# First mixture in pairs of images, and another order of squares, splits and copies at the end of the attention

## The diff under test

A chunk of the first mixture becomes two hidden blocks of one expert for two of the four images (256 slots); a unit of four chunks is two experts of one pair of images. The first pair of a group goes through all eight experts before the second. Each pair has its own region of rows, and the gathers of a pair wait for its own rows alone. GELU is issued as two instructions of 256 columns a chunk, each with its own bias column, and the rows leave by two instructions a unit. `BACK0` and `BACK1` get other ticks; the last five loads of weights follow the rows of the last pair. At the end of the attention, four squares stand together after the second root, a high copy follows each copy of the attention, three squares instead of four come after those, and one low split moves behind the first residual add.

```diff
--- before.py
+++ after.py
...
@@ -263,6 +263,15 @@
         CHUNKS = G * E0 * HC
 
         pair_rows = [y_rows[1][1][0:E1 * P, :], y_rows[2][0][0:E1 * P, :]]
+        PAIR = L0.SPU // 2
+        pair_rows0 = [[rows[0:E0 * PAIR, :] for rows in of] for of in (
+            (y_rows[0][0], y_rows[0][1]), (y_rows[2][1], y_rows[1][1]))]
+
+        def unit0(t):
+            u, st = divmod(t, 2)
+            g, u = divmod(u, 2 * E0)
+            q, e = divmod(u, E0)
+            return g, q, e, st
 
         def with_ticks(mixture, others):
             order = []
@@ -274,14 +283,14 @@
         for b in range(IMG):
             first_others[5 + 4 * b] = [(FIRST_AFTER[b], 1)]
         first_others |= {2: [("gates", 0)], 19: [("gates", 1)], 1: [("hots", 1)]}
-        BACK0 = (49, 54, 55, 56, 57, 58, 59, 60, 61, 62, 63, 65, 67) + (68,) * 9
+        BACK0 = (40, 45, 46, 47, 48, 49, 50, 51, 52, 53, 54, 56, 58, 59, 60, 61, 62, 63, 64, 65, 66, 67)
         for t, name in zip(BACK0, BETWEEN):
             first_others[t] = first_others.get(t, []) + [(name, 0)]
         ORDER0 = []
         for b in range(IMG):
             ORDER0 += [(FIRST_IMAGES[b], 0), (FIRST_AFTER[b], 0)]
         ORDER0 += with_ticks(0, first_others)
-        BACK1 = (8, 10, 11, 12, 14, 15, 16, 18, 19, 20, 21, 22, 24, 25, 26, 27, 28, 29, 29, 30, 30, 31)
+        BACK1 = (7, 12, 13, 14, 15, 16, 17, 18, 19, 20, 21, 22, 24, 25, 26, 27, 28, 29, 29, 30, 30, 31)
         second_others = {1: [("gates", 0)], 7: [("sums", 2)], 35: [("gates", 1)], 54: [("back", 0)]}
         for t, name in zip(BACK1, BETWEEN):
             second_others[t] = second_others.get(t, []) + [(name, 1)]
@@ -290,7 +299,7 @@
         FIRST_SPLITS, BRANCH_SPLITS = E0 - 3, 3
         SPLITS0 = {(FIRST_AFTER[IMG - 1], 0): 1, ("chunk0", 3): 1}
         SPLITS0 |= {("chunk0", 20 + 3 * n): 1 for n in range(EARLY - 2)}
-        Q_SQUARES, K_SQUARES, ROOT_SQUARES, HIGH_SQUARES, PROJ_SQUARES = 6, 14, 11, 3, 4
+        Q_SQUARES, K_SQUARES, ROOT_SQUARES, HIGH_SQUARES, PROJ_SQUARES = 6, 14, 11, 4, 3
         SPLITS1 = {("chunk1", 8 + 3 * n): 1 for n in range(E1 - EARLY)}
         SQUARES1 = {("chunk1", n): 2 for n in range(E1 - EARLY)}
         assert FIRST_SPLITS + BRANCH_SPLITS + sum(SPLITS0.values()) + sum(SPLITS1.values()) == E0 + E1
@@ -356,11 +365,14 @@
                                  YS[:, 0, :].rearrange("p (t d) -> p t d", d=P)).then_inc(o_stored[g], 16)
 
             overflows(sp, overflow_rows)
-            for u in range(G * E0):
-                store_rows(L0, 0, u)
-                k = u - E0
-                if 0 <= k < E1 - EARLY:
-                    sp.dma_start(WF[:, BATCH[2][2] + k, :], l1w[EARLY + k]).then_inc(w_loaded[2], 16)
+            for w in range(G * E0):
+                g, q, e, _ = unit0(4 * w)
+                sp.wait_ge(ys_ready[0], w + 1)
+                sp.dma_start(pair_rows0[g][q][e * PAIR:(e + 2) * PAIR, :].rearrange("(t p) d -> p t d", p=P),
+                             YS[:, w % 2, :].rearrange("p (t d) -> p t d", d=P)).then_inc(ys_stored[0][w % 2], 16)
+                if (g, q) == (1, 1):
+                    for k in range(e, min(e + 2, E1 - EARLY)):
+                        sp.dma_start(WF[:, BATCH[2][2] + k, :], l1w[EARLY + k]).then_inc(w_loaded[2], 16)
             for u in range(E1):
                 store_rows(L1, 1, u)
             for u in range(E1, G * E1):
@@ -562,6 +574,31 @@
                                       HT[:, v, hp, ch * L.SPU + t * P:ch * L.SPU + (t + 1) * P],
                                       weight(L, e, wp, HID + ch * P), start=ch == 0 and t == 0 and n == 0,
                                       stop=ch == HC - 1 and n == 2, skip_group_check=True)
+                return last
+
+            def up_pair0(t):
+                g, q, e, st = unit0(t)
+                pe.wait_ge(w_low, 2 * (e + 1))
+                bank, at = 4 * g + t % 2, (g * E0 + e) * L0.SPU + q * PAIR
+                for k in range(2):
+                    for n, (wp, xp) in enumerate(PARTS):
+                        last = mm(psum[:, bank * BANK + k * PAIR:bank * BANK + (k + 1) * PAIR],
+                                  weight(L0, e, wp, (2 * st + k) * P), XG[:, xp, at:at + PAIR],
+                                  start=n == 0, stop=n == 2)
+                return last
+
+            def down_pair0(t):
+                g, q, e, st = unit0(t)
+                w, part = divmod(t, HC)
+                at = (4 * g + 2 + w % 2) * BANK + part // 2 * PAIR
+                for k in range(2):
+                    for m in range(PAIR // P):
+                        first = part * BANK + k * PAIR + m * P
+                        for n, (hp, wp) in enumerate(PARTS):
+                            last = mm(psum[:, at + m * P:at + (m + 1) * P], HT[:, w % 2, hp, first:first + P],
+                                      weight(L0, e, wp, HID + (2 * st + k) * P),
+                                      start=part == 0 and k == 0 and m == 0 and n == 0,
+                                      stop=st == 1 and k == 1 and n == 2, skip_group_check=True)
                 return last
 
             def up_pair(t):
@@ -609,7 +646,10 @@
                     pe.wait_ge(lo_ready[i], t - LAG[i] + 1)
                     if st == 0 and u >= 2:
                         pe.wait_ge(ys_ready[i], u - 1)
-                    done = down(L, u % L.E, st, u % 2, 4 * (u // L.E) + 2 + u % 2)
+                    if i == 0:
+                        done = down_pair0(t - LAG[0])
+                    else:
+                        done = down(L, u % L.E, st, u % 2, 4 * (u // L.E) + 2 + u % 2)
                     if st == ns - 1:
                         done.then_inc(y_done[i], 1)
                 if i == 1 and t >= CHUNKS // 2:
@@ -623,7 +663,7 @@
                             pe.wait_ge(scale_ready, 2)
                     if t >= 2:
                         pe.wait_ge((gelu_ready, lo_ready[1])[i], t - 1)
-                    up(L, i, t).then_inc(up_done[i], 1)
+                    (up_pair0(t) if i == 0 else up(L, i, t)).then_inc(up_done[i], 1)
 
             def back(i, g, h):
                 pe.wait_ge(diag_ready[g], 2 * (i + 1))
@@ -826,13 +866,14 @@
             for g in range(G):
                 act.wait_ge(ksum_ready, g + 1)
                 op(kn[:, g, 0, :], kn[:, g, 1, :], ACT.Sqrt).then_inc(kroot, 1)
+                if g == 1:
+                    squares(HIGH_SQUARES)
                 high_weights(1)
-            for n in range(FIRST_SPLITS - 2):
-                squares(1 if n < HIGH_SQUARES else 0)
-                high_weights(1)
+            high_weights(FIRST_SPLITS - 4)
             for g in range(G):
                 act.wait_ge(attn_done, g + 1)
                 op(SQ[:, g, :], V(g), ACT.Identity, bias=s("bv")).then_inc(attn_ready, 1)
+                high_weights(1)
             squares(PROJ_SQUARES)
 
             def high_tokens(i, g):
@@ -870,11 +911,15 @@
 
             def gelu_chunk(t):
                 u, ch = t // HC, t % HC
-                g, e, v = u // E0, u % E0, u % 2
-                bank = 4 * g + t % 2
+                v = u % 2
+                g, _, e, st = unit0(t)
+                at = (4 * g + t % 2) * BANK
                 act.wait_ge(up_done[0], t + 1)
-                op(H32[:, ch, :], psum[:, bank * BANK:(bank + 1) * BANK], ACT.Gelu,
-                   bias=s("b1")[:, e * HC + ch:e * HC + ch + 1], scale=pre_scale[:, e:e + 1]).then_inc(gelu_ready, 1)
+                for k in range(2):
+                    col = e * HC + 2 * st + k
+                    last = op(H32[:, ch, k * PAIR:(k + 1) * PAIR], psum[:, at + k * PAIR:at + (k + 1) * PAIR],
+                              ACT.Gelu, bias=s("b1")[:, col:col + 1], scale=pre_scale[:, e:e + 1])
+                last.then_inc(gelu_ready, 1)
                 if ch == HC - 1:
                     act.wait_ge(gelu_ready, t + 1)
                     if u >= 2:
...
@@ -1074,8 +1121,9 @@
             for g in range(G):
                 dve.wait_ge(qbc_done, g + 1)
                 v_.tensor_tensor(Q2[:, g, :], Q2[:, g, :], U(g), ALU.mult).then_inc(qn_ready, 1)
-                low_weights((1, FIRST_SPLITS - 1)[g])
-            for g in range(G):
+                low_weights((1, FIRST_SPLITS - 2)[g])
+            for g in range(G):
+                low_weights(g)
                 dve.wait_ge(proj_done, g + 1)
                 for h in range(NH):
                     v_.scalar_tensor_tensor(out=half(X, g, h), in0=U(g)[:, h * BANK:(h + 1) * BANK], scalar=s("bln"),
@@ -1186,7 +1234,8 @@
                 top, slot, weight = (choice[:, g, a] for a in range(3))
                 v_.tensor_reduce(slot, by_choice(flat(rt, g, 2, 2, E), E), AX_X, ALU.add)
                 v_.scalar_tensor_tensor(out=rowwise(flat(rt, g, 6, 2, E), E), in0=ids,
-                                        scalar=float(P if i == 1 and g == 1 else L.SPU), in1=rowwise(flat(mk, g, 0, 2, E), E), op0=ALU.mult,
```

(33 more changed lines are left out.)

## The program it belongs to

```python
x = x + _L0_conv_ref(_ln_c(x), ...)                 # attention over the pixels
t = _to_tokens(x)
t = t + _L0_ffn_ref(_ln_t(t), ...)                  # first mixture: for e in range(8):
#     h = gelu(x_flat @ w1[e].T + b1[e]); y = h @ w2[e].T + b2[e]; out += comb[:, e:e+1] * y
x = _from_tokens(t, x)
x = x + _L1_conv_ref(_ln_c(x), ...)                 # squeeze, 1x1 and 3x3, relu
t = _to_tokens(x)
t = t + _L1_ffn_ref(_ln_t(t), ...)                  # second mixture: top2_gating, relu, combine
```

## Where the time went without the edit

| what | value |
|---|---|
| median of 3 runs | 427.09 us (425.52 to 427.14) |
| profiled execution | 425.04 us, span 423.2 us |
| TensorE busy | 333.3 us, 79% |
| VectorE busy | 280.7 us, 66% |
| ScalarE busy | 236.6 us, 56% |
| GpSimd busy | 83.7 us, 20% |

### One profiled run, no edit

How to read it: one execution, slowest core, us unless ns; L and a number is a source line. 1 busy time by engine, 2 the same in 40 slices (tenths; PEclk the granted TensorE clock), 3 DMA queues, 4 the chain that set the end, 5 groups by cost and what they waited for, 6 DMA issues and landing times.

```text
span 423.2 us, 7924 instructions
## 1 busy us (share of the span) xinstructions
PE 333.3 (79%) x3149; PEld 248.6 (59%) x3149; DVE 280.7 (66%) x491; ACT 236.6 (56%) x395; POOL 83.7 (20%) x76
## 2 busy tenths in 40 slices
PE   5999888128769879888889637699995798999923
PEld 2979645112346556556565432488584567999923
DVE  2245885883897688998865586477667965765610
ACT  4399866546756758894566623866545154342400
POOL 0000000000120000067600005760000000678342
PEclk9896898757999989999999957999996699999985
DMA  8992000000001001137320001111000000332421
GB/s 308 411 408 105 0 2 0 0 6 2 2 0 51 27 25 51 40 118 191 103 76 0 26 25 50 51 51 28 26 26 14 25 26 26 88 103 70 123 87 50
DMA packets 25562, 29.83 MB, mean 70 GB/s; under 512 B 2352, under 2 KB 21040, under 8 KB 25520
## 3 DMA queue, kind: packets, MB, share of 16 engines
q1 hardware_dynamic: 22416, 24.01, 17.0%
q0 software_dynamic: 2048, 4.20, 3.8%
q10 hardware_dynamic: 1056, 1.05, 0.8%
HBM read 19.82 MB, written 9.44 MB: 69 GB/s over the span
## 4 chain that ended last, share of the span: by engine, by line
PE 37%; DVE 17%; ACT 9%; issue 5%; DMA 1%; POOL 1%; POOLq 0%; DVEq 0%; ACTq 0%
PE psum L561 8%; PE psum L551 8%; PE psum L573 5%; PE psum L581 4%; PE psum L533 4%; PE psum L634 3%; PE psum L704 2%; ACT H L876 2%; DVE HTF L1253 2%; DVE HTF L1247 2%; DVE HTF L1262 2%; DVE WF L1056 2%; ACT HTF L891 2%; DVE XGF L1157 1%; ACT HTF L882 1%
## 5 line engine op out<-in xcount | busy, mean ns | idle before, releaser
L561 PE MATMUL psum<-WF,HTF 128*128 128x128 f16 x1152 | 84.3, 226 | 19.8 <-DVE HTF L1253 16.5
L561 PEld LDWEIGHTS psum<-WF,HTF 128*128 128x128 f16 x1152 | 74.7, 102 | 41.8 <-DVE HTF L1253 24.2
L551 PE MATMUL psum<-XGF,WF 128*128 128x512 f16 (+1 forms) x384 | 80.3, 335 | 7.5 <-DVE HTF L1262 4.7
L1455 POOL DMA_INDIRECT XC<-y_rows,row x32 | 32.8, 1025 | 208.3 <-DMA y_rows<-YS 199.9
L1262 DVE SCALAR_TENSOR_TENSOR HTF<-psum,HTF 128x512 f16<-128x512 f32 x64 | 43.9, 689 | 37.2 <-ACT HTF L891 37.0
L876 ACT ACTIVATE H<-psum,sm,pre_scale 128x512 f32<-128x512 f32 x64 | 49.3, 774 | 33.3 <-PE psum L551 33.2
L891 ACT ACTIVATE HTF<-psum 128x512 f16<-128x512 f32 x64 | 37.9, 595 | 50.7 <-PE psum L573 28.3
L1253 DVE SCALAR_TENSOR_TENSOR HTF<-H,hid_scale,HTF 128x1024 f16<-128x1024 f32 x32 | 42.5, 1330 | 10.0 <-ACT HTF L882 7.3
L551 PEld LDWEIGHTS psum<-XGF,WF 128*128 128x128 f16 x384 | 34.1, 100 | 20.9 <-DVE HTF L1262 6.2
L846 ACT ACTIVATE XGF<-psum 128x1024 f16<-128x1024 f32 x25 | 25.5, 1021 | 26.6 <-PE psum L533 26.3
L1056 DVE SCALAR_TENSOR_TENSOR WF<-WF,WS 128x512 f16<-128x512 f32 x48 | 35.5, 780 | 4.7 <-ACT WF L792 4.7
(11 more groups left out here) (182 smaller groups left out, 471.6 us busy)
## 6 DMA issues: line engine op xcount, KB each, us to landing
WF<-in_l1w SPq DMA_DIRECT2D x16, 512.0 KB, 15.7
WF<-in_l0w SPq DMA_DIRECT2D x8, 512.0 KB, 11.7
y_rows<-YS SPq DMA_DIRECT2D x16, 256.0 KB, 2.3
y_rows<-YS SPq DMA_DIRECT2D x32, 128.0 KB
X<-in_x ACTq DMA_DIRECT2D x2, 512.0 KB, 5.5
out<-X SPq DMA_DIRECT2D x4, 256.0 KB, 2.2
sm<-in_small SPq DMA_DIRECT2D x1, 638.5 KB, 6.5
cst<-in_const SPq DMA_DIRECT2D x1, 576.0 KB, 8.3
```

What stands on the lines that cost most here:

```text
L551: last = mm(psum[:, bank * BANK + k * L.SPU:bank * BANK + (k + 1) * L.SPU], weight(L, e, wp, (st * L.CPS + k) * P), XG[:, xp, u * L.SPU:(u ...
L561: last = mm(psum[:, bank * BANK + t * P:bank * BANK + (t + 1) * P], HT[:, v, hp, ch * L.SPU + t * P:ch * L.SPU + (t + 1) * P], weight(L, e ...
L1455: nc.gpsimd.indirect_dma_start(out=buf[:, j, :], out_offset=None, in_=src, in_offset=bass.IndirectOffsetOnAxis(ap=at[:, j:j + 1], axis=0), ...
```

## Expected

From the middle of the first mixture on, no single engine was taken to bound the kernel. The terms summed 427 - 12 - 1 + 5 + 1 = 420 us, with 1 more for a higher clock: 419, range 410 to 426.

## On the chip

Run time went up by 2.5%.

The changed kernel took 437.89 us, the median of 4 runs (433.11 to 441.17), beside 426.3 us for the kernel before: a ratio of 1.0254, interval 1.0189 to 1.0319. It is slower by about 11 us. Each ratio here, with its 95% interval, leaves out executions over 1.5% above the fastest of their kernel, so it can differ from the ratio of the medians beside it, and the profiled execution of the changed kernel is such a slow one, some 3 us above its median.

The account below looks back on a forecast made before the run.

Parts of the forecast that it names:

- the idle stretch: From 239 to 268 us, group 0's routing and dispatch for the second mixture stand alone; filling it wins 12 us.
- the 90% that was assumed: TensorE's busy share from 215 to 239 us, applied to the gap: 15 us of work need about 17.
- the late loads of the last weights, 1 us: Late loading of the last weights may take back 1 us.
- the halves cost ScalarE 22 us and the kernel 5: First mixture: two half GELUs at 1.12 us, 22 us over 64 chunks; 4 us lost from 150 to 182, 1 before.
- the strongest way to slower: ScalarE bounds the whole first mixture and pays 22 us in full in place of 5: 436 us; slower 0.10.
- the end of the attention wins 1 us: One low split of two instructions, 1.56 us, moves behind the first residual add: 1 us won.

## Afterwards

### Why the prediction was wrong

The main cause of the slowdown is the step that was counted as the gain: the earlier ticks of group 0's steps (a tick is the chunk behind which a step stands), which take them in between the chunks of group 1. With those ticks alone put back, the changed kernel took 429.93 us, 1.0091 of the time before, in place of 437.89 and 1.0254: they cost about 7 of the 11 us. The GELUs issued as two halves cost the other 4.

- **That the idle stretch, with 14 us of idle TensorE in 29 us, gives 12 us on the path once chunks stand in it.** This step failed. TensorE did fill the stretch, 27.26 of 38 us (72%, not the 90% that was assumed) in place of 14.96 of 29, but the second mixture's first ReLU moved from 268.52 to 277.56 us. Nine chunks put beside the steps cost 12.1 us where they cost 16.2 ahead of them, so at most 4 us were hidden, and more was lost elsewhere (the next two points). The same row that gave the idle time had VectorE busy for 19.20 of 29 us: the stretch was a chain of hand-overs through VectorE and ScalarE, each in fixed order, and a chunk placed there takes its turn on both. The trace after shows TensorE behind ScalarE there, three times: ScalarE loads its table of functions anew at a root or an exponential and again at the GELU that follows, 1.28 us each, four times within 13 us. ScalarE, and then TensorE behind it:

```profile
229.51 1.28 ACT L801 ACT_TABLE_LOAD   x1
...
231.12 1.28 ACT L920 ACT_TABLE_LOAD   x1
...
239.32 1.28 ACT L964 ACT_TABLE_LOAD   x1
...
240.95 1.28 ACT L920 ACT_TABLE_LOAD   x1
```

```profile
233.49 0.83 PE L585 MATMUL psum<-XGF,WF 128*128 128x256 f16 x6 [1.74 <-ACT H L920]
...
239.36 0.85 PE L585 MATMUL psum<-XGF,WF 128*128 128x256 f16 x6 [2.85 <-ACT H L920]
...
243.32 1.46 PE L585 MATMUL psum<-XGF,WF 128*128 128x256 f16 x6 [1.82 <-ACT H L920]
```

  The Trainium skill, "ScalarE: Activation LUTs", section "What ACT_TABLE_LOAD costs", gives about 1283 ns for one load; the trace agrees with its 1.28 us. The loads are mostly not a new cost: the whole trace holds 12 of them, and the trace before 11, three of those from 235.95 to 244.05 us; so they add 1.28 us at most. How the 12.1 us divide between the tables, VectorE and the order was not tried by itself.

- **What the early steps ran into was counted at nothing.** The step that takes group 0's second half of rows now stood behind chunk 45, and TensorE waited 3.34 us there for gathers that had started only after the rows of the eighth unit. At the same time GpSimd's products of the gates held a VectorE split for 4.63 us. Three chunks with these steps took 15.4 us, against 10.6 with the old ticks. The products met VectorE with the old ticks too (splits of 0.48 and 1.28 us took 2.12 and 2.74) and in the kernel before (4.63 us), but there TensorE had other work meanwhile: it was busy for 4.53 of the 4.63 us in the kernel before, and for 2.64 of 4.63 after the change. With that step three ticks later the wait for the gathers was gone, but TensorE waited 5.22 us behind VectorE, which the products still held.

- **That the change touches the second mixture only by the late loads of the last weights, 1 us.** This was the wrong place. The squares of these weights ran right behind the first ReLU, at 278.06, and waited for no load. But the second mixture took 161.6 us in place of 154.7 in the profiled executions. The new ticks account for 4.2 us of it, as it took 157.4 with the old ones. With the steps earlier, nothing stands between the last rows of the first mixture and the second mixture, so GpSimd's last gathers and products come later against the second mixture's chunks. The products started 10.0 us after the first ReLU before, 12.8 after the change, and 5.3 with the old ticks; at 12.8 they met the scales of the last weights, where one instruction of VectorE grew from 0.90 to 3.73 us. With these scales two ticks earlier it took 0.17 us and the kernel 435.48 us, 2.4 below the change, though the intervals of the two overlap. The other 2.7 us stay open; at the very end all the kernels in pairs wait 2.0 to 2.6 us for a store, where the kernel before waited 0.61 us for TensorE, and that is a part of them.

- **That the halves cost ScalarE 22 us and the kernel 5.** The loss was about right, the size on ScalarE too large. Two halves take 1.02 us back to back, not 1.12, against 0.78 for a whole one: 0.24 us a chunk and 15 us over 64 chunks. Put into the kernel before, halves alone made it 1.0105 of its time, some 4.5 us; taken out of the change they gave back 0.9%.

- **That the strongest way to slower is ScalarE as the bound of the whole first mixture, 436 us.** It came near the measured 437.89 by luck, as the time was lost on another road: with whole GELUs (the second block of a chunk then gets the first one's bias) and the new ticks the kernel still took 432.45 us, 1.0165 of the time before.

- **That the end of the attention wins 1 us.** This was not settled: the first GELU came at 105.8 us in place of 106.8, but over the traces of the study it lies anywhere from 102.3 to 111.1.

With both the old ticks and whole GELUs the kernel in pairs took 426.25 us, 1.0025 (0.9985 to 1.0066) of the time before. So the two causes make up all of the slowdown that can be measured; what else came with the pairs, the 2.7 us of the second mixture among it, is balanced by gains elsewhere or lies within that interval.

### What to carry to other kernels

An idle stretch of one engine is worth filling only if the engines that make it wait have room too: read the whole row of the stretch, and price a chunk by every engine that it crosses in order. When steps move earlier, look up what they wait for (here gathers that started about 1.6 us apart, one after another) and what they used to keep apart: an idle gap can be the time in which another engine's work passes without harm. Where a change moves the schedule and the form of the work at once, a square of four kernels shows the price of each.

### What the runs showed of the hardware

While GpSimd multiplied two tiles of 128x1024, 3.75 us in all, some VectorE instructions that read and write SBUF, the on-chip memory outside TensorE's result banks (PSUM), stood still until it was done: a split of 0.75 us took 4.63, a scale of ten columns, otherwise 0.17 us, took 3.73 us. Instructions that read PSUM, such as the low splits of the second mixture (0.69 us), ran beside the same products without loss in the kernel before. The Trainium skill, "SBUF — State Buffer", section "Who interferes with whom", says that GpSimd and some forms of VectorE instruction share one pair of ports, which whoever issues first holds for the whole instruction; by that rule the cost to VectorE is set by when they meet and not by its own size, and the trace agrees with its 0.17 and 3.73 us for one instruction at two times. The traces go beyond one instruction: VectorE stood through both of GpSimd's, of 1.90 us each. And the recorded starts do not show who came first, as the held split stands at 197.50 us, 0.32 ahead of GpSimd's 197.82.

TensorE's granted clock fell to half, 1.2 of 2.4 GHz, at the end of such a wait. With the second half of rows three ticks later, TensorE did nothing from 196 to 201 us behind VectorE, and in the 3 us after that it ran at 0.50:

```profile
196.00:201.00 5.00, 0.00 (x1) 0.01 (x1) 4.90 (x3) 1.56 (x3) 2.99 (x2) 0.90 0.03 7
201.00:204.00 3.00, 3.00 (x21) 2.69 (x22) 2.41 (x4) 0.22 (x1) 0.00 (x0) 0.50 0.01 3
```

Twelve matmuls took 1.46 us there in place of the 0.83 just before the wait, so the wait cost more than its own length.
